# Attention and feed-forward block: normalised x of two batches split in token layout and transposed by DMA

### What is the reference?

```python
xn = (x - mean(x)) / sqrt(var(x) + 1e-5)
q, k, v = split(xn @ Wqkv + bqkv, 3)                     # 256 features each
attn = softmax(q @ k.T / sqrt(256)) @ v @ Wo + bo
xf = xn / 128
inter = silu(xf @ w_gate.T) * (xf @ w_up.T)              # 2752 features
inter_q = trunc(clip(inter * 128, -128, 127))
ffn = trunc(clip((inter_q @ w_down.T) * 128, -128, 127))
out = x + attn + ffn
```

### What does the change do?

For batches 2 and 3, ACT and DVE now split the normalised tiles while tokens are still on the partitions, into two views of `tx`, and eight DMA transposes for each batch (four tiles, two parts) write them into `xn`. PE no longer transposes those batches, and the engines' loops over batches are written out. For batches 1 and 2 PE's order is: scores of two tiles, the first Q/K group, scores of the other two tiles, the other three Q/K groups. ACT copies two Q/K groups, splits, and copies the other two. DVE subtracts right after it has normalised. POOL waits for both batches' transposes before its second sums.

```diff
+        x_parts = [tx[:, 1, i, :, :, :].rearrange("p l k s -> p (l k s)").rearrange("p (t n) -> p t n", t=TT)
+                   for i in range(2)]
+        TURNS = 16 * 2 * TT
@@ sync
-            with sp.Fori(2, B) as b:
-                sp.wait_ge(xt_ready, b * TT)
-                load_x(b)
-            sp.wait_ge(xt_ready, B * TT)
+            def turn(b):
+                for t in range(TT):
+                    for part, made in enumerate((xhi_ok, xlo_ok)):
+                        sp.wait_ge(made, b * TT + t + 1)
+                        sp.dma_start(xn[:, b, part, :, t * P:(t + 1) * P], x_parts[part][:, t, :],
+                                     transpose=True).then_inc(turned, 16)
+            sp.wait_ge(xt_ready, 2 * TT)
+            load_x(2)
+            turn(2)
+            load_x(3)
+            turn(3)
@@ gpsimd
-            pool.wait_ge(xhi_ok, 3 * TT)
-            pool.wait_ge(xlo_ok, 3 * TT)
+            pool.wait_ge(turned, 2 * TURNS)
             for k in range(HK):
                 second_sums(k)
-            pool.wait_ge(xhi_ok, B * TT)
-            pool.wait_ge(xlo_ok, B * TT)
@@ tensor: queries_keys(b, which=range(2 * DT))
+                if b == 1:
+                    pe.wait_ge(xhi_ok, b * TT + TT)
+                    pe.wait_ge(xlo_ok, b * TT + TT)
+                else:
+                    pe.wait_ge(turned, (b - 1) * TURNS)
+                for f in which:
@@ tensor: batch(b), b > 0
+                    pe.wait_ge(qk_lo_ok, b * 4 + 4)
+                    scores(b, range(0, 2))
+                    queries_keys(b + 1, [0])
+                    pe.wait_ge(attn_lo_ok, b * DT)
+                    scores(b, range(2, TT))
+                    pe.wait_ge(v_ok, b * TT + TT)
+                    queries_keys(b + 1, range(1, 2 * DT))
@@ vector
+            def split_low(b):
+                for t in range(TT):
+                    dve.wait_ge(xhi_ok, b * TT + t + 1)
+                    nc.vector.tensor_tensor(x_parts[1][:, t, :], x_at[t], x_parts[0][:, t, :],
+                                            ALU.subtract).then_inc(xlo_ok, 1)
@@ vector: batch(b)
                 if more:
                     normalise(b + 2)
+                    split_low(b + 2)
                 ...
                 qk_low(b + 1)
@@ scalar
+            def split_high(b):
+                for t in range(TT):
+                    act.wait_ge(norm_ok, b * TT + t + 1)
+                    if b == 3 and t == 0:
+                        act.wait_ge(turned, TURNS)
+                    nc.scalar.activation(x_parts[0][:, t, :], x_at[t], ACT.Copy).then_inc(xhi_ok, 1)
@@ scalar: batch(b)
                 if more:
                     std_devs(b + 2)
+                    copy_qk(b + 1, which=range(0, DT))
+                    split_high(b + 2)
+                    copy_qk(b + 1, which=range(DT, 2 * DT))
```

More of the change, by code:

```diff
@@ L234, in build @@
         gu_in_ok, dn_in_ok = sem("gu_in_ok"), sem("dn_in_ok")
-        early_in_ok = sem("early_in_ok")
+        early_in_ok, turned = sem("early_in_ok"), sem("turned")
         dn_first_ok, wo_first_ok = sem("dn_first_ok"), sem("wo_first_ok")
@@ L611, in first_queries_keys, with queries_keys @@
                     mm.then_inc(qk_ready, 1)
[L613 to L617, removed]
+            def queries_keys(b, which=range(2 * DT)):
+                if b == 1:
[4 more added lines that the diff above has]
+                for f in which:
                     for k in range(KT):
@@ L684, in batch @@
             def batch(b, flags=False):
[L687 to L698, removed]
+                if b == 0:
+                    transposes(1, [0])
+                    pe.wait_ge(v_ok, TT)
+                    transposes(1, [1])
+                    pe.wait_ge(qk_lo_ok, 4)
+                    scores(0, range(0, 2))
+                    transposes(1, range(2, TT))
+                    pe.wait_ge(v_lo_ok, 1)
+                    scores(0, range(2, TT))
+                    queries_keys(1)
+                else:
+                    pe.wait_ge(qk_lo_ok, b * 4 + 4)
[5 more added lines that the diff above has]
+                    queries_keys(b + 1, range(1, 2 * DT))
                 transpose_probs(b)
@@ L718, in _ @@
             values(0)
-            with pe.Fori(0, B - 2) as b:
+            for b in range(B - 2):
                 batch(b)
@@ L1310, in batch @@
             def batch(b, more=True):
[L1311 to L1314, removed]
+                if b == 0:
+                    x_low(1, range(0, 2))
+                    row_maxima(0, range(0, 2))
+                    x_low(1, range(2, TT))
+                    row_maxima(0, range(2, TT))
+                else:
+                    row_maxima(b, range(TT))
                 exponent_biases(b)
@@ L1621, in flat, with copy_qk @@
                 return a.rearrange("p k c -> p (k c)")
-            def copy_qk(b, bank=0):
-                for f in range(2 * DT):
+            def copy_qk(b, bank=0, which=range(2 * DT)):
+                for f in which:
                     act.wait_ge(qk_ready, b * 4 + (f + 1))
@@ L1735, in batch @@
             def batch(b, more=True):
-                x_high(b + 1, range(TT))
+                if b == 0:
+                    x_high(1, range(TT))
                 exps(b)
@@ L1742, in batch @@
                     half_low()
-                copy_qk(b + 1)
+                    copy_qk(b + 1)
                 prob_t_high(b)
@@ L1749, in batch @@
                 v_high(b + 1)
-            with act.Fori(0, B - 2) as b:
+            for b in range(B - 2):
                 batch(b)
```

### Where does the old version spend its time?

How to read it: one execution, slowest core, us unless ns; L and a number is a source line. 1 busy time by engine, 2 the same in 40 slices (tenths; PEclk the granted TensorE clock), 3 DMA queues, 4 the chain that set the end, 5 groups by cost and what they waited for, 6 DMA issues and landing times.

```text
span 943.4 us, 13812 instructions
## 1 busy us (share of the span) xinstructions
PE 921.6 (98%) x4532; PEld 446.5 (47%) x4532; DVE 790.8 (84%) x1457; ACT 580.5 (62%) x852; POOL 178.4 (19%) x236
## 2 busy tenths in 40 slices
PE   7999999998999999999999999999999999999997
PEld 6566565653444444444444444444444343444443
DVE  7888596577988888888888888888888878998975
ACT  5553434646677766666666666677767555566651
POOL 0008999999000000000000000000000000000000
PEclk8999999998999999999999999999999999999999
DMA  7420200102011111111111111111123774444421
GB/s 269 164 90 1 90 0 22 46 1 90 14 66 64 65 68 67 67 67 67 67 67 67 67 67 67 67 67 67 67 87 114 321 292 157 157 156 156 156 100 45
DMA packets 18745, 87.79 MB, mean 93 GB/s; under 512 B 2320, under 2 KB 3600, under 8 KB 12688
## 3 DMA queue, kind: packets, MB, share of 16 engines
q1 hardware_dynamic: 18704, 87.24, 25.2%
HBM read 67.84 MB, written 18.35 MB: 91 GB/s over the span
## 4 chain that ended last, share of the span: by engine, by line
PE 86%; DVE 7%; DMA 3%; ACT 2%; issue 1%; SPq 0%; ACTq 0%; DVEq 0%
PE ps L789 52%; PE ps L980 12%; PE ps L941 4%; PE ps L619 2%; PE ps L623 2%; PE ps L621 2%; DMA tx<-x_feat 2%; PE ps L667 2%; PE ps L646 2%; PE ps L632 1%; PE ps L634 1%; PE ps L636 1%; PE ps L589 1%; PE ps L600 1%; PE ps L604 1%
## 5 line engine op out<-in xcount | busy, mean ns | idle before, releaser
L789 PE MATMUL ps<-xn,gu_s 128*128 128x512 f16 x672 | 158.8, 379 | 0.2 <-DVE work L1372 0.2
L789 PE MATMUL ps<-xn,gu_w 128*128 128x512 f16 x672 | 152.8, 380 | 4.7 <-DVE has_lo L1121 3.6
L789 PE MATMUL ps<-tx,gu_s 128*128 128x512 f16 x672 | 154.1, 383 | 0.1
L789 PEld LDWEIGHTS ps<-xn,gu_w 128*128 128x128 f16 x672 | 65.8, 98 | 85.1 <-DVE has_lo L1121 4.1
L789 PEld LDWEIGHTS ps<-tx,gu_s 128*128 128x128 f16 x672 | 66.2, 99 | 81.1 <-issue 2.9
L789 PEld LDWEIGHTS ps<-xn,gu_s 128*128 128x128 f16 x672 | 65.7, 98 | 79.5 <-DVE work L1372 0.7
L1360 DVE SCALAR_TENSOR_TENSOR work<-work 128x512 f16<-128x512 f32 (+1 forms) x120 | 84.7, 706 | 4.2
L789 PE MATMUL ps<-tx,gu_w 128*128 128x512 f16 x336 | 79.4, 379 | 0.7 <-DVE work L1378 0.7
L439 POOL PARTITION_ALL_REDUCE has_lo<-lo_sum x28 | 10.5, 374 | 353.7 <-ACT gu_w L1693 253.6
L1353 DVE TENSOR_SCALAR work<-work 128x512 f32<-128x512 f32 (+1 forms) x120 | 51.8, 432 | 26.7 <-ACT work L1763 26.6
L1763 ACT ACTIVATE work<-work 128x512 f32<-128x512 f32 (+1 forms) x88 | 55.0, 625 | 31.0 <-DVE work L1384 21.2
(11 more groups left out here) (225 smaller groups left out, 1763.9 us busy)
## 6 DMA issues: line engine op xcount, KB each, us to landing
gu_in<-w_gu SPq DMA_DIRECT2D x21, 1024.0 KB, 4.8
spare<-w_down SPq DMA_DIRECT2D x7, 1408.0 KB, 7.0
spill<-act_q SPq DMA_DIRECT2D x19, 512.0 KB, 2.6
xn<-spill SPq DMA_DIRECT2D x4, 2048.0 KB, 11.7
tx<-x_feat SPq DMA_DIRECT2D x8, 1024.0 KB, 5.7
gu_in<-x_tok SPq DMA_DIRECT2D x8, 512.0 KB, 3.8
gu_w<-x_tok SPq DMA_DIRECT2D x8, 512.0 KB, 6.3
out<-tx SPq DMA_DIRECT2D x16, 256.0 KB, 2.8
```

The source lines that it names most:

```text
L789: mm = nc.tensor.matmul(ps[:, bank, :], w[k], x[k][part], start=(start and k == 0 and part == 0), stop=(k == HK - 1 and part == 1), skip_g ...
```

### How long did it take before?

| | before |
|---|---|
| median of 3 runs | 946.06 us (945.94 to 948.26) |
| profiled execution, its own time | 945.15 us |
| its span | 943.4 us, mean granted clock 0.991 |
| PE busy | 921.6 us (98%) |
| DVE / ACT / POOL busy | 790.8 / 580.5 / 178.4 us |

### Faster or slower?

Change in run time: +0.56%.

| | before | after |
|---|---|---|
| median | 945.94 us (945.10 to 948.26, 7 runs) | 950.72 us (950.20 to 952.50, 7 runs) |
| ratio after / before | | 1.0056, 95% interval 1.0046 to 1.0065 |
| span of the profiled execution, mean granted clock | 943.4 us, 0.991 | 949.2 us, 0.990 |
| PE busy | 921.6 us | 915.3 us |
| DVE / POOL busy | 790.8 / 178.4 us | 798.3 / 187.6 us |

What follows compares the result with a forecast made beforehand. The prediction took PE to be the limit before the gate and up stage. 8.6 us of gain met about 3.8, 3 and 1 us of losses, leaving near nothing: 946.5 us, likely 939 to 961.

Steps and rivals of the forecast that it cites:

- 64 transposes are worth 8.6 us with the idling: Before gate and up, PE loses the transposes of batches 2 and 3: 7.6 us plus about 1 us idling won.
- The subtraction stands before the low parts, about 6 us for four: DVE's four SBUF subtractions, estimated at 6 us, precede the Q/K and probability low parts; one had taken 1.2 to 1.7 us.
- The first batch loses about 1 us: In the first batch, attention's new waits on the DVE and ACT chains cost about 1 us.
- Values of batch 2 at 137 us: In batch 1, ACT's last split (about 1 us) and four K copies (3.1 us) put values at 137 instead of 134.2.
- About 3 us of waits at the end of batch 1, 3.8 us of missing overlap: In batch 1, PE loses 3.8 us of missing overlap and 3 us of waits at its end.
- GpSimd's second sums of the token parts move little: GpSimd's second sums start at about 151 us, after the last DMA turn should be done, and move little.
- The strongest other way: Before the first Q/K group, eight DMA turns at 4 us each make PE wait about 8 us twice: 960 us.

### Why was the forecast near and the kernel slower than its sum said?

The forecast was 946.5 us (939 to 961) with slower as the likeliest class; 950.7 us was measured, 4.8 us above the kernel before. The direction is luck in part: the forecast's own terms, 8.6 us won against 3.8, 3 and 1 us lost, leave 0.8 us of gain, and the strongest reason that it gave for slower, DMA transposes that PE would wait for, did not happen. The outcome, in one sentence: TensorE (PE) saves 8.8 us of transposes and idle gaps, but in batch 1 both ScalarE's copies of K and VectorE's low parts of Q/K and of the probabilities come later because the split of x now stands ahead of them, and PE loses 10.4 us there, 2.5 us in batch 0 and 1.0 us in batch 2. That the two chains bind together is shown by the runs: with ScalarE's copies put ahead of its split in batch 1 alone the kernel took 952.6 us, with VectorE's low split cut to 32 of 1,024 columns alone (most of the low part of x is then left out) 947.4 us, and with both 943.7 us, which is 7.0 us below the changed kernel where the single effects add up to 1.4.

- "64 transposes are worth 8.6 us with the idling": right. Between attention of one batch and the probability transposes PE gained 4.58 and 4.22 us.
- "The subtraction stands before the low parts, about 6 us for four": the place was right, the size was not. Four took 7.6 us in batch 0 and 8.2 us in batch 1. The forecast took the kernel before's 1.2 to 1.7 us for one such subtraction as measured beside a busy GpSimd, but the fastest, 1.23 us at 56.4 us, ran before GpSimd had begun; the other three took 1.3 to 1.7, and that it can take 2.2 us was not in that row. The Q/K low parts right behind it, also two SBUF inputs, took 6.4 us in batch 0 instead of 5.4, but 5.3 in batch 1 instead of 6.0.
- "The first batch loses about 1 us": this step failed. Attention of batch 0 started 2.8 us later, of which 1.8 us was PE's wait for the probabilities' low parts. Everything in batch 1 begins from there.
- "Values of batch 2 at 137 us": they started at 141.06. The last scores came at 115.1 instead of 111.6 us (batch 0's loss, and a Q/K group of 5.2 us between the scores where the transposes had taken less), the normalisation ended at 137.2 instead of 133.0, and the end of the split and four copies of 0.7 us followed. With the copies put first they started at 135.04.
- "About 3 us of waits at the end of batch 1, 3.8 us of missing overlap": the step that decided, and its size failed. The 6.8 us became 10.4. Of this, 1.8 us is a term that the sum did not have: around the end of PE's idle stretch of 8.5 us, at 141.06, the granted clock read 0.90 (130 to 140 us) and 0.76 (140 to 150 us), and the values took 12.3 us instead of 10.5.
- "GpSimd's second sums of the token parts move little": missed. They started at 157.0 instead of 148.9 us. With the low split cut to 32 columns they started at 149.3, with every DMA transpose in place. In the changed kernel this lateness changed the entry of the gate and up stage little (PE's three gaps sum to 5.4 us instead of 4.7), but where the stage before it was shortened, with the split put behind the copies on ScalarE and behind the low parts on VectorE in batch 1, the 2.8 us won by the first half job of gate and up were gone at 247.5 us, 1.7 us of them in VectorE subtractions that ran beside GpSimd, and the total was 951.8 us.
- The strongest other way, that PE waits about 8 us twice for slow DMA transposes, for a total of 960 us: it did not happen. A transpose of 256 KB landed after 3.4 us, but they overlapped, eight landed within 18 us of the first issue, and they were done 9 us before the first Q/K group asked for them. Its sum was off as well: eight turns of 4 us against 20 us leave 12 us of waiting, not 8. Only when the low split was moved behind VectorE's low parts did PE wait 2.9 us for one.

### What carries over to other kernels?

Work taken off the busiest engine is worth its time only if the engines that feed it are not given work ahead of what it waits for; list, for each moved instruction, what stands behind it in that engine's program order. The wait that a trace names is the one that ended last: before it is repaired, look when the next condition of the same work is met, here 0.4 us earlier on another engine. A gap on PE can cost more than its length: here PE was idle for 8.5 us and then ran its values at the lower clock level for 3.8 us, which cost 1.8 us.

### What did the runs show of the hardware?

VectorE and GpSimd lengthen each other when VectorE subtracts with both inputs in SBUF. VectorE's 128x1024 subtraction took 1.23 us with GpSimd idle (kernel before, 56.40) and 1.62 to 2.29 us beside it (kernel after). Below are the 1.23 us row, and then one subtraction of GpSimd in the kernel after and with VectorE's split cut to 32 columns, both starting near 85 us while VectorE was in its split:

```profile
56.40 1.23 DVE L1228 TENSOR_TENSOR gu_s<-work,gu_s 128x1024 f16<-128x1024 f32 x1 [1.12 <-ACT gu_s L1635]
```

```profile
85.92 2.13 POOL L481 TENSOR_TENSOR tx<-gu_w,tx 128x512 f16<-128x512 f32 x1
```

```profile
84.82 1.15 POOL L481 TENSOR_TENSOR tx<-gu_w,tx 128x512 f16<-128x512 f32 x1
```

The replaced subtraction, with one input in PSUM, shows nothing of it in the kernel before: two took as long beside a busy GpSimd (109.08) as beside an idle one (57.55), and all sixteen of the trace took 1.21 to 1.23 us each.

```profile
57.55 2.35 DVE L1198 TENSOR_TENSOR xn<-ps,xn 128x1024 f16<-128x1024 f32 x2
```

```profile
109.08 2.35 DVE L1198 TENSOR_TENSOR xn<-ps,xn 128x1024 f16<-128x1024 f32 x2
```

The Trainium skill, "SBUF — State Buffer", section "Who interferes with whom", says that a VectorE instruction with two SBUF inputs contends with a GpSimd instruction that reads SBUF, and one with at most one SBUF input does not (outside two modes that use both ports). By that rule, the trace agrees: 2.13 against 1.15 us for GpSimd in the one case, 2.35 against 2.35 us for VectorE in the other. Moving the split from PSUM to SBUF thus made the same subtraction dearer by 0.7 to 1.0 us at its median (1.90 and 2.22 against 1.22 us), and slowed the engine beside it.

The DMA transposes from SBUF to SBUF moved 160 to 215 GB/s in most slices between 89 and 97 us, with the DMA engines busy for 80% to all of their time. The Trainium skill, "DMA: Bandwidth & Descriptors", section "Latency and other measured facts", gives 261 GB/s for transposes with a non-contiguous middle dimension; the measurement here is lower, and decides.
